# High parts of w2: rounding done by DMA transfers from GpSimd in place of ScalarE operations

**Trace summary.** How to read it: one execution, slowest core, us unless ns; L and a number is a source line. 1 busy time by engine, 2 the same in 40 slices (tenths; PEclk the granted TensorE clock), 3 DMA queues, 4 the chain that set the end, 5 groups by cost and what they waited for, 6 DMA issues and landing times.

```text
span 232.8 us, 4025 instructions
## 1 busy us (share of the span) xinstructions
PE 224.0 (96%) x1452; PEld 196.3 (84%) x1452; DVE 168.4 (72%) x298; ACT 117.7 (51%) x336; POOL 116.6 (50%) x137
## 2 busy tenths in 40 slices
PE   7698999999999999999999999999999999999995
PEld 2566599999877899989988899988998899999994
DVE  3757899999599686989548576989658465972612
ACT  3799849966685644664742416644631312131130
POOL 6698789899899641754331601742341402230240
PEclk9999999999999999999999999999999999999999
DMA  6999932210200013111011023111011013121002
GB/s 189 396 408 410 402 122 45 25 23 0 48 1 11 14 23 113 25 24 23 0 25 23 0 25 113 24 25 24 0 23 25 0 23 115 23 46 25 11 11 90
DMA packets 20931, 17.19 MB, mean 74 GB/s; under 512 B 16176, under 2 KB 16816, under 8 KB 20912
## 3 DMA queue, kind: packets, MB, share of 16 engines
q1 hardware_dynamic: 20480, 16.69, 23.0%
q10 hardware_dynamic: 432, 0.26, 0.5%
HBM read 11.17 MB, written 2.10 MB: 57 GB/s over the span
## 4 chain that ended last, share of the span: by engine, by line
PE 84%; DVE 5%; ACT 5%; DMA 3%; issue 2%; POOL 1%; SPq 1%; DVEq 0%
PE HT L340 11%; PE ffn L340 11%; PE HT L341 11%; PE HT L342 11%; PE ffn L342 10%; PE ffn L341 10%; PE in L1331 3%; PE att L340 3%; DMA w_raw<-in_w1T 3%; ACT probs L679 3%; PE att L342 2%; PE att L341 2%; PE att L1278 2%; PE att L1295 2%; PE in L1315 1%
## 5 line engine op out<-in xcount | busy, mean ns | idle before, releaser
L500 POOL TENSOR_TENSOR hT_lo<-h,hT_hi 128x512 fp32r<-128x512 f32 x28 | 36.1, 1293 | 52.5 <-ACT hT_hi L711 52.5
L340 PE MATMUL HT<-xfT,w1T_hi 128*128 128x256 f32 x208 | 58.8, 283 | 0.0
L341 PE MATMUL HT<-xfT,w1T_hi 128*128 128x256 f32 x208 | 58.1, 279 | 0.0
L342 PE MATMUL HT<-xfT,w1T_lo 128*128 128x256 f32 x208 | 58.1, 279 | 0.0
L340 PE MATMUL ffn<-w_hi,hT_hi 128*128 128x512 f32 (+1 forms) x112 | 43.1, 384 | 0.0
L342 PE MATMUL ffn<-w_hi,hT_lo 128*128 128x512 f32 (+1 forms) x112 | 42.4, 379 | 0.0
L341 PE MATMUL ffn<-w_lo,hT_hi 128*128 128x512 f32 (+1 forms) x112 | 42.3, 378 | 0.0
L340 PEld LDWEIGHTS HT<-xfT,w1T_hi 128*128 128x128 f32 x208 | 39.0, 188 | 0.7 <-DVE h L1046 0.3
L341 PEld LDWEIGHTS HT<-xfT,w1T_hi 128*128 128x128 f32 x208 | 39.0, 188 | 0.5
L342 PEld LDWEIGHTS HT<-xfT,w1T_lo 128*128 128x128 f32 x208 | 39.0, 188 | 0.0
L1031 DVE TENSOR_TENSOR_SCAN first<-doubling,in 128x512 bf16<-128x512 bf16 (+1 forms) x32 | 34.7, 1086 | 1.0
(11 more groups left out here) (188 smaller groups left out, 438.4 us busy)
## 6 DMA issues: line engine op xcount, KB each, us to landing
w_raw<-in_w1T SPq DMA_DIRECT2D x7, 512.0 KB, 8.1
w_raw<-in_w SPq DMA_DIRECT2D x7, 512.0 KB, 15.2
out<-rows SPq DMA_DIRECT2D x7, 256.0 KB, 2.3
rows<-in_x SPq DMA_DIRECT2D x1, 1024.0 KB, 18.4
c_raw<-in_c2T SPq DMA_DIRECT2D x1, 640.0 KB, 9.0
rows<-in_x SPq DMA_DIRECT2D x2, 256.0 KB, 3.9
rows<-in_x SPq DMA_DIRECT2D x1, 512.0 KB, 10.0
firstT<-first SPq DMA_TRANSPOSE x32, 2.4
```

Of the source, the lines that this page charges most:

```text
L340: nc.tensor.matmul(ps, lhs_hi, rhs_hi, start=start, stop=False)
L341: nc.tensor.matmul(ps, lhs_hi, rhs_lo, start=False, stop=False)
L342: return nc.tensor.matmul(ps, lhs_lo, rhs_hi, start=False, stop=stop)
L500: nc.gpsimd.tensor_tensor(hT_lo[:, m % 2, :], h[:, m % 2, :], hT_hi[:, m % 2, :].bitcast(f32), ALU.subtract).then_inc(hT_lo_ready, 1)
```

**Starting point.**

- median of 3 runs: 235.6 us (234.82 to 237.66)
- profiled execution: 234.61 us, span 232.8 us
- granted TensorE clock, mean: 1.000
- TensorE busy (PE): 224.0 us, 96%
- VectorE (DVE): 168.4 us, 72%
- ScalarE (ACT): 117.7 us, 51%
- GpSimd (POOL): 116.6 us, 50%
- DMA, share of the 16 engines from 10 to 30 us: 1.02 to 1.03
- DMA rate from 10 to 30 us: 399 to 413 GB/s
- PE busy from 100 to 220 us: 119.98 us

**Computes.**

```python
x = x + tanh(g_xattn) * attention(layernorm(x), ctx, Wq, Wk, Wv, Wskip)   # 16 x 64 x 512
# the feed-forward part, on rows of 512 (inner size 1792 in blocks of 32)
xf = layernorm(x).reshape(B * T, 512)
inter = xf @ c1_w.T @ c2_w.T                       # 1024 x 1792, rank 16
idx = argmax(inter.reshape(B * T, 56, 32), -1) + arange(0, 1792, 32)
h = relu(einsum('bkm,bm->bk', w1[idx], xf))        # one of 32 inner rows per block
x = x + tanh(g_ffn) * einsum('bk,bkm->bm', h, w2t[idx])
```

**Patch.** The fourteen ScalarE operations w2_high(k) go. In their place GpSimd issues seven DMA transfers, load_w2_hi(n), each of two chunks (512 KB) from the same array in DRAM that SyncE's queue reads for w2_raw, straight into w2_hi; source float32, destination float32r. w2_low(k) waits for both transfers of its two chunks. w2 is thus read twice from DRAM. The rest of each engine's order stays.

```diff
@@ gpsimd
+            def load_w2_hi(n):
+                nc.gpsimd.dma_start(w2_hi[:, 2 * n:2 * n + 2, :], w2[:, 2 * n:2 * n + 2, :]).then_inc(s_w2_hi[n], 16)
+
             def w2_low(k):
-                pool.wait_ge(w2_hi_ready, k + 1)
+                pool.wait_ge(s_w2[k // 2], 16)
+                pool.wait_ge(s_w2_hi[k // 2], 16)
                 nc.gpsimd.tensor_tensor(w2_lo[:, k, :], w2_raw[:, k, :], w2_hi[:, k, :].bitcast(f32), ALU.subtract
                                         ).then_inc(w2_lo_ready, 1)
@@ order of gpsimd
             normalise(1, 1)
+            load_w2_hi(0)
+            load_w2_hi(1)
             c1_low()
             mean1(2)
             ctx_low(2)
             w1_high(3)
             rstd2_step(0)
             w2_low(0)
+            load_w2_hi(2)
             rstd2_step(1)
             rstd1_step(2)
             w1_low(2)
...
             w1_low(4)
             w2_low(1)
+            load_w2_hi(3)
             w1_low(5)
...
             w2_low(2)
+            load_w2_hi(4)
             rstd2_step(2)
             w2_low(3)
+            load_w2_hi(5)
             rstd1_step(3)
             w2_low(4)
+            load_w2_hi(6)
             hT_low(0, 2)
             w2_low(5)
             up_low(3)
@@ scalar
-            def w2_high(k):
-                act.wait_ge(s_w2[k // 2], 16)
-                nc.scalar.activation(w2_hi[:, k, :], w2_raw[:, k, :], ACT.Copy).then_inc(w2_hi_ready, 1)
@@ order of scalar
             centre(2)
             w1_high(5)
-            w2_high(0)
-            w2_high(1)
-            w2_high(2)
             xfT_high(0)
             w1_high(6)
...
```

More of the change, by code:

```diff
@@ L231, in flamingo_gated_layer @@
         s_w2 = [sem(f"w2_{n}_in") for n in range(STEPS)]
+        s_w2_hi = [sem(f"w2_{n}_hi_in") for n in range(STEPS)]
         s_first = [sem(f"first{n}_turned") for n in range(FIRSTS)]
@@ L248, in flamingo_gated_layer @@
         w1_pool_lo_ready = sem("w1_pool_lo_ready")
-        w2_hi_ready = sem("w2_hi_ready")
         w2_lo_ready = sem("w2_lo_ready")
@@ L800, in _ @@
             relu(0, 0)
-            w2_high(3)
             c2_high(2)
@@ L806, in _ @@
             w1_high(10)
-            w2_high(4)
             PT_high(2, 0)
@@ L814, in _ @@
             w1_high(11)
-            w2_high(5)
             mean(3)
             w1_high(12)
-            w2_high(6)
             centre(3)
@@ L824, in _ @@
             hT_high(0, 2)
-            w2_high(7)
             mean(4)
@@ L836, in _ @@
             t_high(2)
-            w2_high(8)
             hT_high(0, 4)
             PT_high(3, 1)
-            w2_high(9)
-            w2_high(10)
             hT_high(0, 5)
-            w2_high(11)
-            w2_high(12)
             centre(4)
@@ L849, in _ @@
             norm1(4)
-            w2_high(13)
             up_high(4)
```

**Forecast.** Bound: TensorE from about 30 us, before that a chain through the second layer norm of tiles 0 and 1. 2.3 + 0.5 + 1.6 - 0.5 = +3.9 us gave about 239.5 us, raised to 240.5 us, range 236.8 to 246.

**Effect.** Run time went up by 2.9%.

The changed kernel takes 240.94 us (median of three runs, 240.77 to 244.21) against 235.6 us: slower by a ratio of 1.0288, 95% interval 1.0231 to 1.0344. The profiled execution took 240.94 us, span 239.1 us, so 6.3 us more span than before. ScalarE's busy time fell from 117.7 to 110.7 us; that did not show in the end.

A forecast was written before the change was run, and what follows sets the result against it.

The forecast's parts named there:

- TensorE bounds the kernel from 30 us on, so what the start loses stays lost: TensorE is busy for 119.98 of the 120 us from 100 to 220 us, so early delay isn't made up later.
- Little of ScalarE's removed work is on the chain: Of 7.7 us removed from ScalarE, little lies on the early layer-norm chain; after three operations ScalarE waits for turned xf.
- the 0.5 us of relief: Gain credited for removing fourteen ScalarE operations, subtracted in the predicted total: 0.5 us.
- The delay of rstd2_step(1): GpSimd, early: w2_low(0) waits for its transfer until near 26 us, so rstd2_step(1) starts near 28.3 us, 2.3 us late.
- An issue by GpSimd: Assumed 1 us per DMA issue on GpSimd; two ahead of rstd2_step(0) would move it by some 1.7 us.
- The two terms for GpSimd's fullness: GpSimd nearly full until 62 us: fourth issue costs TensorE 0.5 us, three more ahead of up_low(3) cost 1.6 us.
- the sum of 3.9 us: Predicted total loss: 2.3 + 0.5 + 1.6 - 0.5 = +3.9 us, on 235.6 about 239.5 us.

**Why the prediction was right in size, and where its steps missed.**

The main cause is the one it named: **GpSimd's w2_low(0) waits for the first rounding transfer, and rstd2_step(1), which the second layer norm of tile 1 needs, stands behind it in GpSimd's order.** The transfer was issued at 20.28 us and landed at 28.6 us; the wait was 4.8 us; the rstd2 operation began at 30.57 in place of 26.03 us, and TensorE turned xf 4.57 us late. With w2_low(0) moved behind rstd2_step(1), and all seven transfers kept, that operation began at 26.11 us and TensorE was only 0.2 us late at 34 us. With only the first two transfers kept, which keep this wait, the kernel took 241.15 us, ratio 1.0231, and 4.6 us of its loss lie behind the first issue; the whole change took 240.94 us against 235.6 us, ratio 1.0288.

- **TensorE bounds the kernel from 30 us on, so what the start loses stays lost: right in the main.** Of the 5.6 us that TensorE was late at 40 us 0.4 us came back by 61 us, and 6.3 us were left at the end. But from 65 to 75 us TensorE had been idle for 0.9 us before the change too: it does not bound the kernel there, and there the change cost a further 1.8 us, of which 0.7 us came back.
- **Little of ScalarE's removed work is on the chain: right.** Fourteen operations went, ScalarE's busy time fell by 7.0 us, and it waited 5.0 us for the turned xf. No run measures the 0.5 us of relief that the sum has for it.
- **The delay of rstd2_step(1) was put at 2.3 us and measured 4.54 us: the term that was mis-sized.** The forecast gave the transfer half of 410 GB/s and 2 us of completion, landing near 26 us. The half was right: from 24.2 to 28.6 us GpSimd's queue moved 0.90 MB in 235 packets and SyncE's 0.87 MB in 239. The Trainium skill, DMA: Bandwidth & Descriptors, section Queues, rings and completion order, says that each DMA engine takes turns between the queues with work, packet by packet; this trace agrees. What the forecast lacked is the time ahead of the first packet, 4.0 us while SyncE's queue kept the engines full against 1.3 us for a transfer issued at 40.91 us, and the second transfer, issued 0.75 us behind the first in the same queue, which took part of the 0.90 MB. Why the first packet came so late is open. Rounding was not what made the transfer late: later ones landed in 3.9 us.
- **An issue by GpSimd was assumed at 1 us and measured 0.54 to 0.76 us.** Two ahead of rstd2_step(0) moved it by 0.70 us (0.20 us of them were there before the first issue), not by 1.7 us.
- **The drop of the granted clock was not in the sum.** After 3.93 us of idle TensorE the clock was 0.77 and 0.89 in the next two windows of 5 us, and TensorE fell 1.0 us further behind. With filler in that gap this 1.0 us was not lost there, but a low stretch came later, and the time was 242.49 us.
- **The two terms for GpSimd's fullness, 0.5 us near 40 us and 1.6 us for up_low(3), missed as put.** TensorE's lag went from 5.6 us at 40 us to 5.4 us at 46 us and 5.2 us at 61 us: the later issues reached nothing there. They did not with the wait gone either: in the kernel with the last five transfers only, TensorE stayed 0.4 to 0.5 us late up to 61 us. Only where w2_low(0) had been moved into GpSimd's full stretch as well, at 35.0 us, did TensorE lose 1.9 us by 46 us to it. What the change did instead was to close a gap in GpSimd's work near 70 us: w2_low(8) had waited for ScalarE, and now it was ready at once. VectorE's w1_low(12), a subtraction whose operands are both in SBUF, then took 3.86 in place of 2.04 us, and TensorE idled 2.29 in place of 0.47 us. With only the last five transfers the kernel took 239.0 us (ratio 1.0111) with this long operation; with only the first two it was back at 2.04 us. In a kernel with all seven transfers and w2_low(0) moved to a place with slack, one more wait on GpSimd, which let that subtraction run first, brought it to 2.12 us and the time from 238.05 to 236.65 us. The Trainium skill, SBUF — State Buffer, section SBUF: two separate sides, says that VectorE and GpSimd share a pair of ports under an exclusive lock, which a VectorE operation with two SBUF inputs takes against a GpSimd operation that reads SBUF, each for its whole length. This trace agrees that VectorE is held out: w1_low(12) ended 0.55 us after GpSimd's run of operations did. How many GpSimd operations go first is read from the traces alone: four that began after it in the changed kernel, one before the change.

So the sum of 3.9 us was short (the medians differ by 5.3 us, the spans by 6.3 us). In its place the span has 4.6 us (the wait) + 1.0 us (clock) - 0.4 us by 61 us + 1.8 us (VectorE held out) - 0.7 us after it. The forecast of 240.5 us came near 240.94 us because it was put above its own sum and because two terms that missed stood in for two that were left out.

What stays open, besides the late first packet: moving w2_low(0) away from the critical place did not bring the kernel back to 235 us. Started at 35.0 us it took 239.95 us, started behind hT_low(0, 1) (at 46.7 us in the last kernel) 238.05 us, and with the gap for VectorE 236.65 us. The first of these lost 1.9 us to GpSimd's own work, and the second 0.9 us to a 128x1 operation of VectorE that took 1.29 in place of 0.16 us beside a GpSimd subtraction. In the first and the last VectorE also waited 2.75 and 1.86 us for masks turned by DMA, which landed in up to 5.3 and 4.4 us in place of 3.2. That the rounding transfers in the same engines cause this was not tested alone. Open too is the granted clock of 0.50 to 0.72 from 10 to 15 us in four of the profiled executions, ahead of every difference between the kernels: their times hold something that the changes don't account for.

**What to carry to other kernels.**

Work taken from an engine with slack is worth nothing; what counts is what its replacement makes wait, and behind what. Before a DMA wait is put into an engine's order, look at the next operation behind it that the critical chain needs, and price the landing by how full the DMA engines are at that time (here 8.3 us against 3.9 us for the same 512 KB): half of the rate was the right price for the bytes, but not for the 4.0 us ahead of the first packet, nor for a second transfer in the same queue. A wait that disappears can hurt as well: the gap it left on GpSimd was what let a VectorE subtraction through.

**What the runs showed of the hardware.**

- A 512 KB rounding transfer issued by GpSimd landed in 8.3 us while SyncE's queue kept the engines full, and in 3.9 us otherwise. Its first packet came 4.0 us after the issue against 1.3 us; from there on the two queues moved 0.90 and 0.87 MB in the same 4.4 us.
- A subtraction of 128x512 from two SBUF operands on VectorE took 0.69 us at 31.64 us and 3.86 us beside GpSimd operations that followed each other without a gap. GpSimd's 128x1 operation of 0.18 us took 0.63 us when VectorE got in ahead of it.
- Issuing one such transfer occupied GpSimd for 0.54 to 0.76 us.
